# A scan with ScalarE's steps in later slots, and an attention closing with its inverse denominators spread by TensorE

### What is the reference?

```python
# layer 1, per token t: 256 inner channels, 16 states n
xc = silu(conv4(x_in)); dbl = xc @ x_proj.T          # dt (8), B (16), C (16)
delta = softplus(dt @ dt_proj.T + bias)
h = exp(delta * A[n]) * h + delta * B[n] * xc        # lax.scan over t
y = sum_n(h * C[n]) + xc * D;  out = (y * silu(z)) @ out_proj.T
# layer 3, attention
att = softmax(causal(q k^T / 4));  out = att @ v;  t = t + out @ w_proj
```

### What was edited?

In the scan only the numbers in two lists move. ScalarE's steps stand 4 to 6 slots later, so that each is six or seven slots behind TensorE's product, where it was two; VectorE's steps stand one slot later. In the closing, the inverse denominators are loaded once as 8 rows, and TensorE spreads them over the channels with a product by a constant of ones (`heads`, 8 x 128). GpSimd now adds the contexts, VectorE multiplies the sum by the spread inverse, which it reads from PSUM, and adds to `X`. The contexts are loaded in halves, and the store and the reload of the inverse stand between them in SP's queue.

```diff
...
     return {
         "c_ident": np.eye(P, dtype=np.float32),
         "c_mean": np.full((P, P), 1.0 / P, np.float32),
+        "c_heads": np.where(np.arange(NH3)[:, None] == r[None] // D3, 1.0, 0.0).astype(np.float32),
         "c_group": np.where(r[:, None] // 4 == r[None] // 4, 0.25, 0.0).astype(np.float32),
         "c_causal": np.where(r[None] > r[:, None], NEG, 0.0).astype(np.float32),
         "c_window": MASKS,
...
     with ExitStack() as c:
         m = Memory(nc, c)
         w = m.sb("l3_w", [P, 3 * P])
-        w_out = m.sb("l3_w_out", [P, P])
+        w_out, heads = m.sb("l3_w_out", [P, P]), m.sb("l3_heads", [NH3, P])
         v_all = m.sb("l3_v_all", [P, BATCH * NH3 * QT * (D3 + 1) + 32])
         with ExitStack() as c2:
             w_loaded = Memory(nc, c2).sem("l3_w_loaded")
...
             def _(sp):
                 sp.dma_start(w[:, :], dram["L3_attn_w_attn"]).then_inc(w_loaded, 16)
                 sp.dma_start(w_out[:, :], dram["L3_attn_w_proj"]).then_inc(w_loaded, 16)
-                sp.wait_ge(w_loaded, 32)
+                sp.dma_start(heads[:, :], dram["c_heads"]).then_inc(w_loaded, 16)
+                sp.wait_ge(w_loaded, 48)
 
             @block.vector
             def _(dve):
...
             layer_norm(nc, k, "l3a_ln", X, XN, "eps5")
             split_qkv(nc, k, "l3p", XN, w, v_all, qk_dram.ap())
         attention_pairs(nc, k, "l3s", 1.0 / D3 ** 0.5, v_all, qk_dram, ctx_dram, den_dram)
-        add_heads(nc, "l3f", X, ctx_dram, den_dram, inv_dram, w_out)
+        add_heads(nc, "l3f", X, ctx_dram, den_dram, inv_dram, w_out, heads)
 
 
 def split_qkv(nc, k, tag, XN, w, v_all, qk_dram):
...
                     dve.tensor_copy(rows[:, B % 2, :], max_ps[0:4 * SB, g % M_RING, 0:P]).then_inc(reduced, 1)
 
 
-def add_heads(nc, tag, X, ctx_dram, den_dram, inv_dram, w_out):
+def add_heads(nc, tag, X, ctx_dram, den_dram, inv_dram, w_out, heads):
 
     with ExitStack() as c:
         m = Memory(nc, c)
-        ctx_out, ctx_odd, inv = (m.sb(f"{tag}_{n}", [P, BATCH, T]) for n in ("ctx", "ctx_odd", "inv"))
+        even, odd = (m.sb(f"{tag}_{n}", [P, BATCH, T]) for n in ("even", "odd"))
+        ctx = m.sb(f"{tag}_ctx", [P, 2, CH])
         den, den_odd, small = (m.sb(f"{tag}_{n}", [P, BATCH, NH3 * T // P]) for n in ("den", "den_odd", "small"))
-        mix_ps = m.ps(f"{tag}_mix_ps", [P, 2, CH])
-        den_loaded, den_summed, inverted, inv_stored, summed, divided, mixed, added = (
-            m.sem(f"{tag}_{n}") for n in ("den_loaded", "den_summed", "inverted", "inv_stored", "summed", "divided", "mixed", "added"))
-        loaded, inv_loaded = ([m.sem(f"{tag}_{n}{b}") for b in range(BATCH)] for n in ("loaded", "inv_loaded"))
+        inv = m.sb(f"{tag}_inv", [NH3, BATCH, T])
+        inv_ps, mix_ps = m.ps(f"{tag}_inv_ps", [P, 2, CH]), m.ps(f"{tag}_mix_ps", [P, 2, CH])
+        den_loaded, den_summed, inverted, inv_stored, inv_loaded, spread, summed, divided, mixed, added = (
+            m.sem(f"{tag}_{n}") for n in ("den_loaded", "den_summed", "inverted", "inv_stored", "inv_loaded", "spread", "summed",
+                                          "divided", "mixed", "added"))
+        loaded = [[m.sem(f"{tag}_loaded{b}{half}") for half in range(2)] for b in range(BATCH)]
         block = c.enter_context(nc.Block())
 
         def wide(a):
             return a.rearrange("b h (g x) -> (h g) b x", g=P // NH3)
+
+        def need(eng, sem, count):
+            if count > 0:
+                eng.wait_ge(sem, count)
+
+        def at(g):
+            return slice(g % NSB * CH, (g % NSB + 1) * CH)
 
         @block.sync
         def _(sp):
             sp.dma_start(den[:, :, :], wide(den_dram[0])).then_inc(den_loaded, 16)
             sp.dma_start(den_odd[:, :, :], wide(den_dram[1])).then_inc(den_loaded, 16)
-            for b in range(BATCH):
-                sp.dma_start(ctx_out[:, b, :], ctx_dram[0, b]).then_inc(loaded[b], 16)
-                sp.dma_start(ctx_odd[:, b, :], ctx_dram[1, b]).then_inc(loaded[b], 16)
+
+            def load(b, half):
+                part = slice(half * T // 2, (half + 1) * T // 2)
+                sp.dma_start(even[:, b, part], ctx_dram[0, b][:, part]).then_inc(loaded[b][half], 16)
+                sp.dma_start(odd[:, b, part], ctx_dram[1, b][:, part]).then_inc(loaded[b][half], 16)
+
+            load(0, 0)
             sp.wait_ge(inverted, 1)
             sp.dma_start(wide(inv_dram.ap()), small[:, :, :]).then_inc(inv_stored, 16)
+            load(0, 1)
             sp.wait_ge(inv_stored, 16)
-            for b in range(BATCH):
-                sp.dma_start(inv[:, b, :], bass.AP(tensor=inv_dram, offset=b * NH3 * T, ap=[[T, NH3], [0, D3], [1, T]]))\
-                  .then_inc(inv_loaded[b], 16)
+            sp.dma_start(inv[:, :, :], inv_dram.ap().rearrange("b h t -> h b t")).then_inc(inv_loaded, 16)
+            load(1, 0)
+            load(1, 1)
 
         @block.tensor
         def _(pe):
-            for g in range(NCH):
-                pe.wait_ge(divided, g + 1)
-                if g >= 2:
-                    pe.wait_ge(added, g - 1)
-                pe.matmul(mix_ps[:, g % 2, :], w_out[:, :], ctx_out[:, g // NSB, g % NSB * CH:(g % NSB + 1) * CH], start=True, stop=True)\
-                  .then_inc(mixed, 1)
+            pe.wait_ge(inv_loaded, 16)
+            for n in range(NCH + 2):
+                if n < NCH:
+                    need(pe, divided, n - 1)
+                    pe.matmul(inv_ps[:, n % 2, :], heads[:, :], inv[:, n // NSB, at(n)], start=True, stop=True).then_inc(spread, 1)
+                g = n - 2
+                if g >= 0:
+                    pe.wait_ge(divided, g + 1)
+                    need(pe, added, g - 1)
+                    pe.matmul(mix_ps[:, g % 2, :], w_out[:, :], ctx[:, g % 2, :], start=True, stop=True).then_inc(mixed, 1)
 
         @block.gpsimd
         def _(pool):
-            for b in range(BATCH):
-                pool.wait_ge(inv_loaded[b], 16)
-                for g in range(NSB):
-                    at = slice(g * CH, (g + 1) * CH)
-                    pool.wait_ge(summed, b * NSB + g + 1)
-                    pool.tensor_tensor(ctx_out[:, b, at], ctx_out[:, b, at], inv[:, b, at], ALU.mult).then_inc(divided, 1)
+            for g in range(NCH):
+                b, half = g // NSB, g % NSB // (NSB // 2)
+                pool.wait_ge(loaded[b][half], 32)
+                pool.tensor_tensor(even[:, b, at(g)], even[:, b, at(g)], odd[:, b, at(g)], ALU.add).then_inc(summed, 1)
 
         @block.vector
         def _(dve):
...
             dve.tensor_tensor(den[:, :, :], den[:, :, :], den_odd[:, :, :], ALU.add).then_inc(den_summed, 1)
             dve.wait_ge(den_summed, 1)
             dve.reciprocal(small[:, :, :], den[:, :, :]).then_inc(inverted, 1)
-            for b in range(BATCH):
-                dve.wait_ge(loaded[b], 32)
-                for g in range(NSB):
-                    at = slice(g * CH, (g + 1) * CH)
-                    dve.tensor_tensor(ctx_out[:, b, at], ctx_out[:, b, at], ctx_odd[:, b, at], ALU.add).then_inc(summed, 1)
-            for g in range(NCH):
-                dve.wait_ge(mixed, g + 1)
-                x = X[:, g * CH:(g + 1) * CH]
-                dve.tensor_tensor(x, x, mix_ps[:, g % 2, :], ALU.add).then_inc(added, 1)
+            for n in range(NCH + 2):
+                if n < NCH:
+                    dve.wait_ge(summed, n + 1)
+                    dve.wait_ge(spread, n + 1)
+                    need(dve, mixed, n - 1)
+                    dve.tensor_tensor(ctx[:, n % 2, :], even[:, n // NSB, at(n)], inv_ps[:, n % 2, :], ALU.mult).then_inc(divided, 1)
+                g = n - 2
+                if g >= 0:
+                    dve.wait_ge(mixed, g + 1)
+                    x = X[:, g * CH:(g + 1) * CH]
+                    dve.tensor_tensor(x, x, mix_ps[:, g % 2, :], ALU.add).then_inc(added, 1)
 
 
 L2_MAX, L2_EXP, L2_W, L2_LAG = 2, 2, 4, 3
...
                 act.wait_ge(S["em_done"], rnd.round(1, 1))
                 act.activation(ln1[:, :, :], em[:, :, :], ACT.Ln, bias=one[:, :]).then_inc(S["ln_done"], 1)
 
-            steps = [(3, parts_of_x(0)), (5, parts_of_x(1)), (8, tanh_of_z(0)), (9, tanh_of_z(1)), (14, copy_rows),
-                     (19, magnitude(1)), (20, magnitude(0)), (21, decayed_magnitude), (23, log)]
+            steps = [(7, parts_of_x(0)), (9, parts_of_x(1)), (13, tanh_of_z(0)), (14, tanh_of_z(1)), (19, copy_rows),
+                     (23, magnitude(1)), (24, magnitude(0)), (25, decayed_magnitude), (27, log)]
 
             def first(rnd):
                 run(steps, rnd)
...
                 dve.wait_ge(S["delta_done"], rnd.round(2, 1))
                 dve.tensor_tensor(delta[:, rnd.buf, :, :], relu[:, :, :], ln1[:, :, :], ALU.add).then_inc(S["delta_done"], 1)
 
-            steps = [(7, make_x), (11, make_gate), (16, low_rows), (23, round_off), (24, log_error), (25, add_error), (26, make_delta)]
```

(1 more changed line is left out.)

### What does the profiler show before the change?

The page is one execution under the profiler, slowest core; times in us unless marked ns, Lnnn a source line. Parts: engine busy times, 40 slices in busy tenths (PEclk is TensorE's granted clock), DMA queues, the critical chain, the costliest instruction groups (busy, mean ns, idle before and its releaser), DMA issues. The chain is left out here.

```text
span 7070.7 us, 95113 instructions
## 1 busy us (share of the span) xinstructions
PE 6013.1 (85%) x30519; PEld 3509.4 (50%) x30519; DVE 5171.5 (73%) x9587; ACT 3581.7 (51%) x6312; POOL 1765.6 (25%) x1498
## 2 busy tenths in 40 slices
PE   6989667776777799997769999999993899999998
PEld 4767322222222376663333333333331488888886
DVE  5757667776777665656668888888873378888887
ACT  4868544443444444342026666666662455555554
POOL 1222244443444244451000000000001223333331
PEclk9999888887888899998879999999996999999999
DMA  1000011111111000000020000000005322222221
GB/s 45 2 9 2 14 52 51 48 48 48 48 53 49 14 1 1 1 4 0 2 113 25 24 26 25 21 20 15 25 7 155 71 55 55 55 55 55 55 55 44
DMA packets 152861, 255.53 MB, mean 36 GB/s; under 512 B 41564, under 2 KB 121412, under 8 KB 141156
## 3 DMA queue, kind: packets, MB, share of 16 engines
q1 hardware_dynamic: 152404, 249.91, 13.2%
HBM read 208.62 MB, written 40.70 MB: 35 GB/s over the span
## 5 line engine op out<-in xcount | busy, mean ns | idle before, releaser
L624 DVE TENSOR_REDUCE l3s_part_max<-l3s_max_ps 128x1 f32<-128x512 f32 (+3 forms) x2304 | 1349.9, 641 | 253.8 <-PE l3s_max_ps L546 183.0
L603 ACT ACTIVATE l3s_weights<-l3s_exp_ps 128x1024 f32<-128x1024 f32 (+3 forms) x1152 | 1036.1, 952 | 659.5 <-PE l3s_exp_ps L525 402.6
L1641 ACT ACTIVATE lf_w<-lf_w_ps 128x512 fp32r<-128x512 f32 x1024 | 653.7, 644 | 623.8 <-PE lf_w_ps L1582 600.6
L1674 DVE TENSOR_TENSOR lf_w<-lf_w_ps,lf_w 128x512 fp32r<-128x512 f32 x1024 | 700.3, 685 | 235.2 <-ACT lf_w L1641 234.9
L2436 DVE TENSOR_TENSOR_SCAN ss_h<-ss_decay_ps,ss_state,ss_drive 128x512 f32<-128x512 f32 x512 | 640.0, 1274 | 274.5 <-ACT ss_decay_ps L2331 251.8
L546 PE MATMUL l3s_max_ps<-l3s_k,l3s_q 48*128 48x512 f32 (+3 forms) x2304 | 743.6, 473 | 91.3 <-DVE l3s_part_max L624 35.8
L2375 POOL TENSOR_TENSOR ss_drive<-ss_dx,ss_b_row 128x1024 f32<-128x1024 f32 x256 | 636.2, 2488 | 667.4 <-DVE ss_h L2436 666.7
L1582 PE MATMUL lf_w_ps<-lf_toep,lf_u 128*128 128x512 f32 x3072 | 756.4, 395 | 10.5 <-POOL lf_toep L1564 8.9
L1600 PE MATMUL lf_y_ps<-lf_w,stu_nk 128*128 128x512 f32 x3072 | 741.9, 390 | 0.0
L546 PEld LDWEIGHTS l3s_max_ps<-l3s_k,l3s_q 48*128 48x128 f32 x2304 | 321.9, 189 | 750.2 <-DVE l3s_part_max L624 634.6
L1582 PEld LDWEIGHTS lf_w_ps<-lf_toep,lf_u 128*128 128x128 f32 x3072 | 577.7, 188 | 145.7 <-issue 9.7
(11 more groups left out here) (354 smaller groups left out, 9999.2 us busy)
## 6 DMA issues: line engine op xcount, KB each, us to landing
ss_b_row<-ss_rows_dram SPq DMA_DIRECT2D x68, 1024.0 KB, 4.6
stu_toep_raw<-stu_spectra SPq DMA_DIRECT2D x256, 260.0 KB, 5.0
l_qk<-l3p_part SPq DMA_DIRECT2D x8, 2048.0 KB, 10.7
l3s_q<-l_qk SPq DMA_DIRECT2D x64, 128.0 KB
l3s_k<-l_qk SPq DMA_DIRECT2D x64, 128.0 KB
l_ctx<-l3s_out SPq DMA_DIRECT2D x256, 32.0 KB
stu_u_freq<-sf_u_hat SPq DMA_DIRECT2D x64, 128.0 KB, 2.4
lf_u_raw<-stu_u_freq SPq DMA_DIRECT2D x64, 128.0 KB, 5.5
```

The costliest lines, as they stand in the source:

```text
L603: act.activation(weights[:, e % PW_RING, :, q0:CH], exp_ps[:, e % E_RING, :, q0:CH], ACT.Exp, scale=scale)\
L624: dve.tensor_reduce(part_max[:, u, t, ck:ck + 1], max_ps[:, g % M_RING, 0:width], AX, ALU.max).then_inc(reduced, 1)
L1641: act.activation(w[0][:, G % WB, :, b, :, par], w_of(n), ACT.Copy).then_inc(high, 1)
L1674: dve.tensor_tensor(w[1][:, G % WB, :, b, :, par], w_of(n), w[0][:, G % WB, :, b, :, par].bitcast(F32), ALU.subtract)\
```

### What were the times without the change?

| | us |
|---|---|
| median of 3 runs (7085.54 to 7100.34) | 7087.21 |
| the profiled execution, its own time | 7072.52 |
| its span in the trace | 7070.7 |
| stretch of the scan, 925 to 2357, span | 1432 |
| VectorE busy in it | 1087.97 |
| TensorE busy in it | 1011.85 |
| stretch of the closing, 5343 to 5424, span | 81 |

### Did it help?

Change in run time: -0.79%.

The changed kernel takes 7035.67 us (median of three runs, 7027.22 to 7042.05) against 7087.21: ratio 0.9921, 95% interval 0.9896 to 0.9946. The gain is 51.5 us where 93 were forecast; 7035.67 lies just outside the forecast's own range (6960 to 7030) and inside the stated one (6930 to 7057), towards its slow end. The two stages went opposite ways. From the first scan to the last, the scan stage falls from 1412.6 to 1354.9 us (57.7 less, 65 forecast). From the first load of denominators to the end of the last addition to X, the closing grows from 79.0 to 87.6 us (8.6 more, where 28 less were forecast). Together that is 49.1; the profiled spans differ by only 36.9 (7070.7 and 7033.8), since three stretches that the change doesn't touch came out 6.0, 3.3 and 3.0 us longer in this one execution, within the scatter of the runs.

What follows compares the result with a forecast made beforehand. Waits bound it: VectorE's on ScalarE's exponential in the scan, the inverse's store and reload behind contexts in the closing. Scan 65 + closing 28 = 93 us off 7087.2 gives 6994; own range 6960 to 7030 (0.66), stated 6930 to 7057.

Steps and rivals of the forecast that it cites:

- C row: Scan: the second weighing waits for TensorE's product behind the projection of x; 1.76 us stay in first chunk, 2.88 in second.
- xc: Scan, VectorE slot 8: starts 2.52 us after scan 7, held by GpSimd's product, not 1.19; 1.33 lost a chunk.
- gate: Scan, VectorE slot 12: waits for ScalarE's work at slots 13 and 14, about 1.9 us against 1.19; 0.75 lost.
- low rows: Scan, VectorE slot 17: waits for ScalarE's copy of the rows behind a state copy; 1.3 us lost a chunk.
- round-off: Scan, VectorE slot 24: an even slot, held up by GpSimd's product; 1.33 us lost a chunk.
- the wait behind dx: Scan, chunk's end: scan 30 waits for GpSimd's last product; 1.36 us lost in first chunk, covered in the second.
- The rival in which GpSimd and VectorE run side by side: Scan: GpSimd's products don't hold up VectorE at slots 8, 24 and 26; 50 us more gained, 6944; chance 0.15.
- the waits only move: Scan: state copies and lags cost all of the 65 us, only the closing's gain is left; 7059; chance 0.13.
- three slow ones and 29 fast: 33.8: Closing: of TensorE's 32 products three take 1.6 us at the lower clock, 29 take 1.0; 33.8 us in all.
- all at the lower level: Closing, bound: all 32 products at the lower clock level take 51.2 us, end 5412, gain 11.
- The reload: Closing: inverse stored near 5354.5, its 256 KB reloaded behind 2 MB near 5360; bounds 5357.5 and 5366.
- The rival on the slower side: Scan: TensorE falls to its lower clock level, each such block costs 0.93 us; 7232 with all 256; chance 0.06.

### Why was the prediction half right?

**The scan: right in mechanism and nearly in size.** The pair shown gained 6.83 us where 8.1 were forecast. Per step and chunk, forecast and measured: C row 1.76 and 1.75 in the first chunk, 2.88 and 3.30 in the second; xc 1.33 and 0.31 + 0.82 = 1.13; gate 0.75 and 0.88; low rows 1.3 and 1.29, with 0.22 of issue behind; round-off 1.33 and 0.24 + 0.90 = 1.14; add_error 1.1 and 0.98; delta back at 1.19; the wait behind dx 1.36 and 1.99. Not foreseen was a wait of 0.43 and 0.56 on another C row. Its product stands behind the projection of the rows, and the sum ahead of both took 3.14 us for four passes, where it takes 1.88 at the upper level. The measured terms less those of the forecast are +0.88 in the first chunk and +0.80 in the second; the sum over states at the pair's end (`ss_y`) came 0.5 earlier. That leaves 1.2 of the 1.27 missing. Eight such pairs would miss 10 of the 65; the stage misses 7.3, since two other pairs gained more (9.8 and 8.3).

Who holds the shared ports decided three of these terms, and the run with xc at slot 9 is the test of one: 2.02 became 1.20 with nothing else moved. The rival in which GpSimd and VectorE run side by side falls; so does "the waits only move", since 57.7 us stayed.

**The closing: wrong, in two terms.** The store was right (3 us forecast, 4.0 measured), the rest was not.

- *The products.* The step that failed is "three slow ones and 29 fast: 33.8". From the first product to the last addition 62.4 us went by (5319.92 to 5382.30): 28.6 of the 36.6 us between forecast and measurement. It took for granted that the clock rises under any busy TensorE, as it does under the mixes in the earlier trace rows. With padded spreads the same stretch took 31.1 us: the count was right, the fast price of 1.0 a little high (0.86 measured), and the assumption about the clock was not right. Even the bound "all at the lower level", 51.2, was too low: its 1.6 us came from a row at 0.54, whose last half microsecond was at the upper level; its passes at 0.50 start every 0.85 us, 1.7 a product, which makes 54.4. The other 8 us are the alternation: a product that follows one of the other kind takes 2.0.
- *The reload.* 5.5 us forecast, with a bound of 11.5, and 13 measured. The rate of 428 GB/s and the 2.7 us of the earlier trace rows belong to transfers over 128 partitions. This one goes to 8, in rows of 16 KB. The first product came 24.5 us after the first load where 16.1 were forecast, 8.4 us late.

28.6 and 8.4 are 37.0, against 36.6 missing. That the total still fell inside the stated range is luck of its width: the closing, nearly a third of the forecast gain, went the other way. The rival on the slower side had the right cause in the wrong stage. It had TensorE fall to the lower level in the scan, where the clock rose instead (from 0.82 to 0.86 over the stage, before and after in the rows below); it was the closing whose products lost 28.6 us at that level.

```profile
929.50:2342.10 1412.60, 1002.27 (x1829) 396.12 (x1829) 1082.85 (x946) 576.62 (x1057) 672.81 (x272) 0.82 0.13 50
...
929.50:2290.40 1360.90, 945.61 (x1832) 367.75 (x1830) 1112.76 (x947) 592.48 (x1061) 658.10 (x274) 0.86 0.14 52
```

### What carries over to other kernels?

A step moved behind its producer gives back the producer's wait, but each new place has a price of its own; here 17 of the 23.8 us of a pair stayed or came back in that way, and the forecast had read 15.7 of them beforehand, from who holds the shared ports at that slot and from what stands ahead in each queue. A product that is new to a stage is priced with both levels of the clock as cases, and first looked for elsewhere in the trace by its contracted rows: the kernel before had 8-row products (dt in the scan) and 32-row products (`fs_ps`), and the latter ran at 0.50. A small reload is priced from a transfer of its own shape and not by its bytes alone. In this case it was best left out, since TensorE could read the data where they were.

### What did the runs show of the hardware?

- Products with 8 contracted rows, alternating with products of 128 rows, held the granted clock at 0.50 for as long as they alternated (5325 to 5377) without an idle gap. Products with 32 rows, with no others between them, did so for 13.9 us. With the 8 rows padded by zeros to 128 it rose to 1.00. What in the few rows keeps it down was not measured, nor any number of rows between.
- 256 KB to 8 partitions, in rows of 16 KB, took 6.6 us with nothing ahead (one execution) and 9.4 to 14.0 with contexts ahead (eight), against 2.7 to 128 partitions in rows of 1 KB. The loads beside it were slowed as well: about 120 GB/s in all, where about 400 are usual in this stage.
- The longer of VectorE's waits for a row of C went with the granted clock: 3.30 us with 0.69 over the 8 us ahead, 1.99 with 0.79, in the same place of two kernels.
- On VectorE not only `tensor_tensor` was held up by GpSimd's product: `scalar_tensor_tensor` with two tiles in SBUF took 2.02 instead of 1.20, and `tensor_scalar` with one took 1.58 instead of 0.68.
